# Reordering the seam between a selective scan and the second FFN on four engines

### What does this kernel compute?

```python
y = _chunked_scan(xh, dt, A, B, C)            # 64 heads of 8, state 128
y = (y + xh * D[:, None]).reshape(b, l, 512)
yg = y * silu(z)
yn = yg * rsqrt(mean(yg * yg) + EPS) * norm_weight
x = x + yn @ out_proj_w.T                     # 512 -> 256
# second FFN, weights ternary
xn = layer_norm(_layernorm(x))
h = gelu(xn @ ternary(w_fc).T)                # 256 -> 1024
x = x + 0.5 * (layer_norm(h) @ ternary(w_proj).T)
```

### What was edited?

Only the order of issue changes; every operation, operand and wait is as before. GpSimd's `norm(4)` moves ahead of `rms_scale(2)`. ScalarE takes `squared(n - 1)` first in each turn of the scan, and `high(4)` ahead of tile 3's square and copy. VectorE takes `rest(4)` ahead of `residual(2)`. TensorE takes `turn_rows(4)` ahead of `turn(3)`, and `hidden(2, 0)` ahead of `output(3)`.

```diff
@@ -316,11 +316,12 @@
             nc.gpsimd.tensor_tensor(hopT[:, :, :], endT[:, 0:HOPS, :], endT[:, 1:CPS, :], ALU.mult).then_inc(s_hopT, 1)
             skip(0)
             for n in range(TILES):
+                if n == TILES - 1:
+                    norm(4)
                 if n >= 1:
                     rms_scale(n - 1)
                 if n < TILES - 1:
                     skip(n + 1)
-            norm(4)
             rms_scale(TILES - 1)
             norm(5)
             ffn_scale(2)
@@ -517,14 +518,15 @@
                 silu(i, 1)
             nc.scalar.preload_act_table_set("gelu_and_others")
             for n in range(TILES):
+                if n >= 1:
+                    squared(n - 1)
                 if n < TILES - 1:
                     copies(n + 1)
                 if n >= 1:
                     turned(n - 1)
-                    squared(n - 1)
+            high(4)
             squared(TILES - 1)
             turned(TILES - 1)
-            high(4)
             gelu(2, 0)
             top(2, 0)
             gelu(2, 1)
@@ -857,8 +859,8 @@
                     normed(4)
                 scanned(n)
                 gate(n)
+            rest(4)
             residual(TILES - 2)
-            rest(4)
             residual(TILES - 1)
             stats(5)
             hidden(2, 0)
@@ -1188,10 +1190,10 @@
                     output(n - 1)
             pe.wait_ge(s_state, HOPS)
             warm(WARM6, ps_s)
+            turn_rows(4)
             turn(TILES - 1)
-            turn_rows(4)
+            hidden(2, 0)
             output(TILES - 1)
-            hidden(2, 0)
             hidden(2, 1)
             hidden(2, 2)
             project(2, 0)
```

### What did one profiled run look like?

The page is one execution under the profiler, slowest core; times in us unless marked ns, Lnnn a source line. Parts: engine busy times, 40 slices in busy tenths (PEclk is TensorE's granted clock), DMA queues, the critical chain, the costliest instruction groups (busy, mean ns, idle before and its releaser), DMA issues. The chain is left out here.

```text
span 132.2 us, 1719 instructions; the slowest of 8 cores (127.7 to 132.2 us)
## 1 busy us (share of the span) xinstructions
PE 105.2 (80%) x567; PEld 69.1 (52%) x567; DVE 85.1 (64%) x211; ACT 67.2 (51%) x126; POOL 23.4 (18%) x42
## 2 busy tenths in 40 slices
PE   0674269999992599899999998998982998999900
PEld 0132038788881277685452423543542677888700
DVE  0320896942396878999991989969927255639770
ACT  3157596746684119689878504114032249666100
POOL 2100200000032225003233310603340120003030
PEclk9999999999999869999999999999999689999997
DMA  2799983000000000000000000000000000000202
GB/s 91 188 214 253 377 286 143 0 5 0 0 5 0 5 0 0 0 0 0 0 0 0 0 0 0 5 2 0 0 0 0 0 0 5 0 0 0 82 5 89
DMA packets 3580, 5.80 MB, mean 44 GB/s; under 512 B 1264, under 2 KB 2672, under 8 KB 3440
## 3 DMA queue, kind: packets, MB, share of 16 engines
q1 hardware_dynamic: 3280, 5.59, 14.0%
q10 hardware_dynamic: 288, 0.07, 0.2%
HBM read 5.13 MB, written 0.52 MB: 43 GB/s over the span
## 5 line engine op out<-in xcount | busy, mean ns | idle before, releaser
L954 PE MATMUL ps_a<-xhi,w_fc_tern 128*128 128x256 f16 x64 | 17.4, 304 | 2.5 <-DVE w_fc_tern L676 2.5
L610 DVE SCALAR_TENSOR_TENSOR g_parts<-g,fc_s,g_parts 128x512 f16<-128x512 f32 x16 | 12.0, 749 | 10.7 <-ACT g_parts L363 10.6
L358 ACT ACTIVATE g<-ps_a,fc_s 128x512 f32<-128x512 f32 x16 | 11.0, 685 | 13.1 <-PE ps_a L956 13.1
L956 PE MATMUL ps_a<-xlo,w_fc_tern 128*128 128x256 f16 x64 | 17.4, 304 | 0.0
L363 ACT ACTIVATE g_parts<-g,fc_s 128x512 f16<-128x512 f32 x16 | 11.5, 722 | 0.6
L581 DVE BATCH_NORM_STATS2 xstat<-x 128x6 f32<-128x256 f32 x12 | 4.5, 418 | 11.1 <-DMA x<-in_u 11.0
L274 POOL TENSOR_TENSOR g_rstd<-g_eps,neg_half 128x2 f32<-128x2 f32 x4 | 3.7, 916 | 41.2 <-DVE g_eps L634 41.2
L954 PEld LDWEIGHTS ps_a<-xhi,w_fc_tern 128*128 128x128 f16 x64 | 7.1, 111 | 5.1 <-DVE xlo L604 3.4
L1163 PE MATMUL ps_c<-w_out_sb,ygT 128*128 128x256 f32 x32 | 9.3, 440 | 0.3 <-ACT ygT L512 0.3
L997 PE MATMUL ps_q<-ones_f 128*128 128x512 f16 x16 | 6.7, 565 | 3.4 <-DMA ident_sb<-in_ident 3.4
L1163 PEld LDWEIGHTS ps_c<-w_out_sb,ygT 128*128 128x128 f32 x32 | 6.5, 212 | 3.7 <-issue 1.5
(11 more groups left out here) (175 smaller groups left out, 224.5 us busy)
## 6 DMA issues: line engine op xcount, KB each, us to landing
w_in_raw<-in_w_in SPq DMA_DIRECT2D x1, 1344.0 KB, 13.7
w_fc_raw<-in_w_fc SPq DMA_DIRECT2D x2, 512.0 KB, 7.9
w_proj_raw<-in_w_proj SPq DMA_DIRECT2D x2, 512.0 KB, 11.2
x<-in_u SPq DMA_DIRECT2D x2, 256.0 KB, 7.7
w_out_sb<-in_w_out SPq DMA_DIRECT2D x1, 512.0 KB, 5.8
out<-x SPq DMA_DIRECT2D x4, 128.0 KB, 2.3
spread_sb<-in_spread SPq DMA_DIRECT2D x1, 256.0 KB, 8.7
keep_sb<-in_chunk_keep SPq DMA_DIRECT2D x1, 128.0 KB, 10.1
```

The lines of the kernel that those rows point to most:

```text
L358: nc.scalar.activation(g[:, i % 3, :], ps_a[i % 2][:, :], ACT.Gelu, scale=fc_scale).then_inc(s_gelu, 1)
L610: nc.vector.scalar_tensor_tensor(pair_view(glo, r, j), halves(g[:, i % 3, :]), g_scale, pair_view(ghi, r, j), ALU.mult, ALU.subtract).then ...
L954: nc.tensor.matmul(ps_a[i % 2][:, b * HALF:(b + 1) * HALF], w_fc_tern[:, k, cols], xhi[STAGE[u]][:, k, tok], start=(k == 0), stop=False)
L956: last = nc.tensor.matmul(ps_a[i % 2][:, b * HALF:(b + 1) * HALF], w_fc_tern[:, k, cols], xlo[STAGE[u]][:, k, tok], start=False, stop=(k = ...
```

### How fast was the old version?

| | us |
|---|---|
| Median of 3 runs (range) | 133.59 (133.54 to 133.82) |
| Profiled execution, its own time | 133.98 |
| Span of its slowest core, of which the profile tells (all cores) | 132.2 (127.7 to 132.2) |
| TensorE matmul busy | 105.2 (80%) |
| VectorE busy | 85.1 (64%) |
| ScalarE busy | 67.2 (51%) |
| GpSimd busy | 23.4 (18%) |

### What was expected?

It took a chain of waits, not an engine's load, to bound the kernel at the seam. 1.9 + 1.3 + 0.3 = 3.5 us, less some 0.3 for collisions, gave 3.2 us, so 130.4 us, range 129.3 to 132.3.

### Did it help?

Run time went down by 2.8%.

| | before | after |
|---|---|---|
| Median, us (range) | 133.56 (132.79 to 133.82) | 129.73 (129.21 to 130.19) |
| Profiled execution, its own time | 133.98 | 129.21 |
| Span of its slowest core | 132.2 | 127.4 |

The ratio is 0.972, 95% interval 0.965 to 0.979: about 3.8 us faster.

The account below looks back on a forecast made before the run.

Parts of the forecast that it names:

- The late power: At the seam: GpSimd's norm power starts about 1.9 us earlier, tile 3's gating follows, and the path gains 1.9 us.
- The clock: Tile 3's output product: with transposes and FFN block ahead, TensorE idles less and the clock holds, gaining 1.3 us.
- The FFN block ahead of the product: Behind tile 3's product: 3.7 us shrinks to near 2.7, tile 3's copy adds about 0.6; net about 0.3 us.
- The scan: Scan: should move little, as TensorE's output products stand on the path, though squares and GpSimd's products leave earlier.
- Collisions: VectorE and GpSimd: some 0.3 us taken off the summed gain for their collisions.
- The rival: Scan: GpSimd's earlier products by D delay state updates about 1 us a tile, clock still falls: 134.2 us; slower 0.04.

Follow-up runs that it names:

- the reorder at the seam alone: Kernel before with only high(4), rest(4), turn_rows(4) and hidden(2, 0) moved up; 134.73 us against 135.02 on another chip, ratio 0.999.

### Why was the prediction right, and which step of it credited the wrong part?

**The cause.** The kernel is about 3.8 us faster because GpSimd's power for the norm of half 4 no longer waits behind the power for tile 2's gate. (Half 4 is the first two tiles of the second FFN.) That one wait was paid twice: VectorE stood idle 2.70 us and started tile 3's gating late, and TensorE, idle 2.77 us in turn, lost its clock on six of eight cores ahead of tile 3's output product or during it. With only the norm's power moved ahead on GpSimd, the kernel took 129.64 us against a median of 133.63 before (ratio 0.971), as good as the whole change in timed runs (0.972).

**The late power.** The prediction gave 1.9 us for starting the norm's power when the variance is ready. Measured: from tile 0's to tile 3's `y_scan`, the VectorE instruction with which a tile's gating begins, it took 23.58 us before and 21.70 after, 1.88 us, on every core. The wait shrank to 0.81 us, and next to nothing of the gain was lost on the way, as the last state product was indeed ready.

**The clock: right that it would hold, wrong about what holds it.** The prediction credited the transposes of half 4 and the FFN block put ahead of the output product, and gave 1.3 us. With the norm's power alone moved, the product took 1.99 us on all eight cores, with nothing moved on TensorE. With the reorder at the seam alone, the power still late, the clock fell on six of eight cores of one chip, the product there took 2.3 to 3.1 us, and no gain showed in the time (ratio 0.999, 0.993 to 1.004); on the four cores of another chip that could be read it held. So the reorder does not hold the clock reliably; the shorter wait does, by leaving 0.45 us (0.88 us with the power alone) of idle time in place of 2.77. That idle time is the cause was shown by filling it: with 12 filler products in place of 1 and nothing else changed, the product took 1.99 us on all eight cores, and the stretch from tile 3's `y_scan` to the first low part of the second FFN fell from 9.81 us on the profiled core (10.76 on two others) to 8.13. The low clock therefore cost 1.68 us on the profiled core. Of these, 1.29 are the product (3.28 to 1.99 us), the 1.3 of the prediction. The other 0.39 lie behind it, where the low clock also slowed the FFN block: from the product's end to the first projection it took 3.68 us before and 3.29 with the norm's power alone moved. The prediction had them, unnoticed, in what it gave to the block's new place. That the time came out near the forecast although the clock was credited to the wrong part is in part luck: the late power was moved in the same change.

**The FFN block ahead of the product: the net came out, its two parts did not.** The prediction took 1.0 us off the path behind the product (3.7 to 2.7 us) and put 0.6 us on it, because tile 3's copy would wait for the high-part copy; it wrote 0.3 us for the net, where its own numbers give 0.4. The copy did not wait: it starts 0.81 us behind the end of tile 3's gating in both kernels (102.21 against 101.40 us before, 99.72 against 98.91 after). What delays the product is the block itself, by 0.45 us: the product starts 4.20 us behind tile 3's `y_scan` after the change, and 3.75 us with the block put back behind the product, as in the kernel before. Behind the product 1.08 us went (3.68 to 2.60), of which 0.39 are the clock's. With a product that is 0.1 us shorter when the block stands ahead of it, what is left to the block is 0.33 us: 8.13 us in that stretch when it is put back, 7.80 with it ahead. So the 0.3 us was met because errors cancelled. It is all that the reorder at the seam contributes once the power is early.

**The scan.** The prediction said that it moves little; that is so. ScalarE's early squares took GpSimd's products off two state updates (1.29 to 0.69 us each), yet the interval is 21.7 us whether or not they are shortened: TensorE's output products stand on the path there. Before, the next state product starts at 85.87 us and after at 85.27, each time as the output product ahead of it ends (85.94 and 85.34 by the profile's modelled ends). What the squares do is the same thing by another way. Taken alone, with GpSimd's order unchanged, they gave 129.95 us, because GpSimd was done with tile 2's gate 1.66 us before the norm needed it. The two parts are alternatives, not terms to be added, which the prediction did not see.

**Collisions.** The 0.3 us set aside for them did not come: the start of the norm's products to `y_scan` took 0.65 us before and after. So the sum was 1.88 + 1.68 + 0.33 = 3.89 us on the profiled core, where 3.2 was forecast; the median moved by 3.8 us. The rival, in which GpSimd's earlier products hold up the state update, did not happen: the update started 0.07 us ahead of the product, and the product took the longer time.

### What carries over to other kernels?

Look for a short instruction that an in-order engine holds back behind one whose input comes later; here 0.70 us of GpSimd work, 1.9 us late, cost 3.6 us on the profiled core. Then read what stands idle because of it: the price of the idle time itself may be as large as the wait, once TensorE's clock falls. When a change has several parts, ask whether two of them remove the same wait, since their gains then do not add, and read the clock on every core and on more than one chip before calling it held.

### What did the runs show of the hardware that was not expected?

The same idle time does not give the same clock. Before, TensorE was idle 2.77 us on all eight cores; the product behind it took 3.28 us or more on six and 1.99 us on two. On two of the six the four transposes right behind the idle time already took 1.12 us in place of 0.66; on the other four they took 0.66 and only the product was slow. With 0.56 and 1.55 us idle, and four transposes between, the clock fell on six of eight cores of one chip and on none of four cores of another. In the five kernels whose longest idle time there was 0.89 us or less (the whole change, the norm's power alone, the squares alone, the filler, the block put back), all 40 cores ran the product in 1.89 to 1.99 us. What decides in between these runs was not settled.

A GpSimd product and a VectorE state update that meet cost only the one that starts second, and a lead of 0.07 us decides: 0.69 and 1.55 us with VectorE ahead, 1.07 and 1.29 us with GpSimd ahead.
